# A graph layer with masked attention on one core: a type check inside a product, and residual biases moved into the last step

## What was changed

- The flag is made ahead of the first scores on DVE (step 0). The first masked scores are written into `prob` (the tile of the probabilities) instead of `score`, and their addition (L698) moves from `first_scores` to `first_softmax`, behind DVE's check.
- On PE the type check of step 1 moves from behind the y product to behind its second chunk: 18 of the 27 matmuls stand ahead of it, 9 behind it.
- `residual` can take a part of the tiles. That of group 14 moves from the drain's start into step 15, behind that of group 13. That of group 15 is made in two halves: tiles 0 and 1 in step 15 between the third and the fourth copy of the xw product, tiles 2 and 3 in the drain between the second addition of group 14 and h_low. The first addition of group 15 waits for both.

```diff
+            first_score = prob[:, :, :]
+
             def first_scores():
 
                 first = adj_sb[:, 0:T, :]
                 dve.wait_ge(score_done, 1)
-                dve.scalar_tensor_tensor(out=score[:, :, :], in0=first, scalar=0.0,
+                dve.scalar_tensor_tensor(out=first_score, in0=first, scalar=0.0,
...
+
+            def first_softmax():
+
                 dve.wait_ge(soft, 2)
-                dve.tensor_tensor(offset[:, :, :], score[:, :, :], offset[:, :, :], ALU.add).then_inc(soft, 1)
-
-            def first_softmax():
-
+                dve.tensor_tensor(offset[:, :, :], first_score, offset[:, :, :], ALU.add).then_inc(soft, 1)
...
-            def residual(i, o):
+            def residual(i, o, tiles=slice(0, T)):
...
-                dve.tensor_tensor(x_res[:, s, :, :], x_res[:, s, :, :],
-                                  wo_bias[:, :].unsqueeze(1).broadcast_to((P, T, D)),
+                dve.tensor_tensor(x_res[:, s, tiles, :], x_res[:, s, tiles, :],
+                                  wo_bias[:, :].unsqueeze(1).broadcast_to((P, tiles.stop - tiles.start, D)),
                                   ALU.add).then_inc(x_res_ready, 1)
...
-                    dve.wait_ge(x_res_ready, g + 1)
+                    dve.wait_ge(x_res_ready, g + (2 if o == GROUPS - 1 else 1))
...
+                    edge_flag()
                     first_scores()
-                    edge_flag()
                     dve.wait_ge(bias_ready, AP)
                     general_path()
...
                 if o >= 2:
                     residual(i, o - 2)
+                if o == GROUPS - 1:
+                    residual(i, o - 1)
...
                     xw_copy(i, o, t)
+                    if o == GROUPS - 1 and t == T - 2:
+                        residual(i, o, slice(0, T // 2))
...
-                residual(0, o - 1)
                 softmax_scores(0, o)
                 add_residual(0, o - 1, 0)
                 turn_probs(0, o)
                 add_residual(0, o - 1, 1)
+                residual(0, o, slice(T // 2, T))
                 h_low(0, o)
                 for t in range(2, T):
                     add_residual(0, o - 1, t)
                 softmax_sums(0, o)
-                residual(0, o)
...
-            def y_product(i, o):
+            def y_product(i, o, chunks=range(K)):
...
                 for c, k in in_turn(K, 2 if o == 0 else 1):
+                    if c not in chunks:
+                        continue
...
             def step(i, o):
-                y_product(i, o)
+                if o == 1:
+                    y_product(i, o, range(K - 1))
+                    general_path()
+                    y_product(i, o, (K - 1,))
+                else:
+                    y_product(i, o)
...
                 if o >= 2:
                     out_product(i, o - 2, range(T))
-                else:
-                    general_path()
                 aggregate(i, o - 1)
```

## What the kernel has to compute

```python
adj = dep_type_matrix != 0
dep_emb = dep_emb_table[dep_type_matrix]
hi_t = einsum(h, W1[:384])[:, :, None, :] + einsum(dep_emb, W1[384:]) + W1_b
hj_t = einsum(h, W2[:384])[:, None, :, :] + einsum(dep_emb, W2[384:]) + W2_b
A = softmax(where(adj, sum(hi_t * hj_t, -1), -1e9), axis=2)
h1 = relu(einsum('bij,bjd->bid', A, h) @ gcn_w + gcn_b)
out = layernorm(x + h1 @ Wo_w + Wo_b)
```

## The kernel as it stood

| | us |
|---|---|
| median of 3 runs (lowest, highest) | 387.67 (387.36, 388.64) |
| profiled execution, own time | 388.98 |
| its span, first to last instruction | 386.94 |
| mean granted clock of TensorE | 0.989 |
| PE busy | 373.2 (96%) |
| DVE busy | 315.6 (82%) |
| ACT busy | 140.2 (36%) |
| POOL busy | 25.0 (6%) |
| chain that ended last | PE 91%, DVE 6% |

### One profiled run, no edit

One profiled execution on the slowest core, in us unless ns is written; L12 is line 12 of the kernel. 1 busy time (PEld: TensorE's weight loads), 2 busy tenths in 40 slices (PEclk: granted clock), 3 DMA queues, 4 the chain that ended last, 5 costly groups with the idle time before them and its releaser, 6 DMA issues.

```text
span 386.9 us, 10029 instructions
## 1 busy us (share of the span) xinstructions
PE 373.2 (96%) x3953; PEld 342.8 (89%) x3953; DVE 315.6 (82%) x688; ACT 140.2 (36%) x259; POOL 25.0 (6%) x63
## 2 busy tenths in 40 slices
PE   8999899999999999999999999999999999999890
PEld 7697889999998989999898999989899999989890
DVE  1797879797988979797897979799797979876786
ACT  3473422333443243334433333444324334422213
POOL 0000001001010100101010010101010010101004
PEclk9999899999999999999999999999999999999997
DMA  9999415245324425443532534452352440222204
GB/s 212 229 216 267 93 41 120 88 82 164 84 83 135 113 82 91 153 81 111 125 89 92 108 125 81 142 102 81 114 121 90 81 163 2 88 79 84 81 2 163
DMA packets 60983, 43.14 MB, mean 111 GB/s; under 512 B 42910, under 2 KB 60832, under 8 KB 60960
## 3 DMA queue, kind: packets, MB, share of 16 engines
q1 hardware_dynamic: 60528, 42.23, 43.6%
q10 hardware_dynamic: 432, 0.59, 0.4%
HBM read 30.23 MB, written 12.58 MB: 111 GB/s over the span
## 4 chain that ended last, share of the span: by engine, by line
PE 91%; DVE 6%; issue 1%; POOL 1%; ACT 0%; DVEq 0%; POOLq 0%
PE turn L1026 50%; PE wide L1026 24%; PE ps_score L1092 7%; PE wide L1144 6%; PE wide L970 2%; PE ps_score L937 1%; DVE x_res L742 1%; DVE stats L764 1%; PE turn L1144 1%; DVE y L755 1%; DVE probT L668 1%; PE wide L946 0%; DVE xT_lo L815 0%; PE turn L1171 0%; POOL rstd L366 0%
## 5 line engine op out<-in xcount | busy, mean ns | idle before, releaser
L476 ACT ACTIVATE yT<-wide,u_col 128x512 f32<-128x512 f32 x48 | 33.0, 689 | 105.5 <-PE wide L1026 105.5
L1026 PE MATMUL turn<-gw_hi,xT_hi 128*128 128x386 f32 x192 | 66.7, 347 | 0.0
L1026 PE MATMUL turn<-gw_lo,xT_hi 128*128 128x386 f32 x192 | 65.2, 340 | 0.0
L1026 PE MATMUL turn<-gw_hi,xT_lo 128*128 128x386 f32 x192 | 65.1, 339 | 0.0
L830 DVE TENSOR_TENSOR xw<-turn,xw_bias 128x385 f32<-128x385 f32 x64 | 35.1, 556 | 32.7 <-PE turn L1026 32.1
L1026 PE MATMUL turn<-wo_hi,h_hi 128*128 128x384 f32 x180 | 60.3, 335 | 0.0
L1026 PE MATMUL turn<-wo_hi,h_lo 128*128 128x384 f32 x180 | 60.2, 334 | 0.0
L1026 PE MATMUL turn<-wo_lo,h_hi 128*128 128x384 f32 x180 | 60.2, 334 | 0.0
L1026 PE MATMUL wide<-xT_hi,g_hi 128*128 128x512 f32 x144 | 57.3, 398 | 0.0
L1026 PE MATMUL wide<-xT_lo,g_hi 128*128 128x512 f32 x144 | 57.0, 396 | 0.0
L1026 PE MATMUL wide<-xT_hi,g_lo 128*128 128x512 f32 x144 | 56.8, 395 | 0.0
(11 more groups left out here) (117 smaller groups left out, 548.2 us busy)
## 6 DMA issues: line engine op xcount, KB each, us to landing
x_res<-in_x SPq DMA_DIRECT2D x16, 768.0 KB, 4.7
x_in<-in_x SPq DMA_DIRECT2D x60, 192.0 KB, 4.1
out<-y SPq DMA_DIRECT2D x14, 768.0 KB, 3.6
adj_sb<-in_adj SPq DMA_DIRECT2D x4, 512.0 KB, 9.0
out<-y SPq DMA_DIRECT2D x8, 192.0 KB, 1.9
y<-in_x SPq DMA_DIRECT2D x4, 192.0 KB, 7.9
w_d<-in_L_gnn_W_w ACTq DMA_DIRECT2D x3, 192.0 KB, 3.9
w_d<-in_L_gnn_W_w SPq DMA_DIRECT2D x3, 192.0 KB, 3.7
```

Source lines behind the costliest of these rows:

```text
L476: act.activation(yT[:, c, :], wide[c][:, :], ACT.Identity, bias=u_col[:, c:c + 1]).then_inc(yT_ready, 1)
L1026: mm = pe.matmul(dst, lhs, rhs, start=(k == 0 and n == 0), stop=(k == K - 1 and n == 2))
```

## A guess before measuring

TensorE, busy nearly throughout, was taken to bound the kernel. Terms: 387.67 - 3.31 - 0.67 - 1.40 + 0.15 = 382.4 (381.9 from the profiled execution); forecast 382.2, own range 380.6 to 383.2, whole range to 384.8.

## Timing with the edit

The kernel now needs 1.1% less time.

The changed kernel takes 383.69 us (median of 4 runs, 383.29 to 384.25) against 388.12 for the kernel before beside it: a ratio of 0.9885 (95% interval 0.9852 to 0.9917), or 4.4 us less. On another chip it was 0.9887 (0.9848 to 0.9927). The forecast of 382.2 had the sign right and was 1.5 us too low. The time lies outside the forecast's own range (380.6 to 383.2), inside the whole one (to 384.8), and between the forecast and rival 1 (384.4). The four runs of before fall into two groups (387.36 and 387.67, 388.57 and 388.64), and 388.12 is the middle between them. Beside the experiments the median of before was 387.76 to 388.02; there the changed kernel took 3.9 us less by the medians and 4.4 by the ratio (e5).

The account below looks back on a forecast made before the run.

Parts of the forecast that it names:

- rival 1: Step 1's stop still ends at 40.28, the block coming no sooner; only the tail pays: 384.4 us, chance 0.20.
- Reading of the stop: Step 1's aggregation stops 1.4 us because the instruction block behind the branch's target is held up by loads.
- Part 1: Flag ahead of the first scores in step 0: VectorE's check ends sooner, bringing the softmax chain forward 0.67 us.
- Part 2: TensorE's check inside step 1's product: about 2 us of queued work cover it, so it costs nothing.
- The remaining stop: Step 1's aggregation: the earlier branch gets its block in time, stop 0, gaining 1.40 us; bounds 0 to 2.1.
- The low clock: Behind step 1's stop TensorE ran at 1.2 GHz; without the stop 1.87 us go, not assumed for the median run.
- Part 3: Residual biases of groups 14 and 15 leave the drain for covered places: 1.67 + 1.64, together 3.31 us gained.
- The h_lo charge: Step 1's next product: its third tile waits for the bank h_lo frees; 0.15 us charged with the signal.
- Rival 3: Branch inside step 1's product meets an unloaded block, TensorE stands: 389.8 us; slower from arrival about 39.3; chance 0.03.
- Rival 2: A moved residual bias isn't covered at its new place, half the tail's gain is lost: 383.9 us, chance 0.06.

Follow-up runs that it names:

- e5: The changed kernel unaltered, measured again on another chip: 384.09 us against 388.02 for the kernel before, ratio 0.9887.
- e4: The kernel before with only the two x_res loads (groups 0 and 1) issued later, behind group 3's x load: 386.38 us against 387.76.
- e6: The changed kernel with 16 more matmuls in TensorE's skipped code: 384.47 us against 388.02 for the kernel before.
- e8: The changed kernel without 18 matmuls of TensorE's skipped code: 383.06 us against 388.02 for the kernel before.
- e7: The changed kernel with 48 more matmuls in TensorE's skipped code: 389.03 us against 388.02 for the kernel before.
- e9: The kernel before with only the flag moved ahead of the first scores: 388.72 us against 387.79, ratio 1.0017.
- e11: The changed kernel with only the second of the two x_res loads issued behind group 3's x load: 383.52 us against 387.79 for the kernel before.
- e2: The kernel before with the early flag and TensorE's check inside the product, residual biases unmoved: 386.99 us against 387.76, ratio 0.9989.
- e1: The kernel before with only the moved and halved residual biases: 384.68 us against 387.76, ratio 0.9904.
- e3: The changed kernel with both x_res loads (groups 0 and 1) issued behind group 3's x load: 382.70 us against 387.76 for the kernel before.
- e12: The kernel before with the residual changes, early flag and both x_res loads late, TensorE's check in its old place: 382.45 us, ratio 0.9851.

## Afterwards

### Why the prediction was right and where it was wrong

**Reading of the stop: right.** It was an inference that the stop is a block of instructions held up by the loads. e4 and e6 to e8 show both halves: without the loads there is no stop, and the stop lies at a place in the code that skipped code moves. In the nine traces with a stop (e7's is in the product) it ends 2.3 to 2.6 us behind the start of the packet, as the 2.3 of the prediction had it.

**Part 1, 0.67 us: right in the trace**, 2.32 against 2.99 us. VectorE's reads ran while its two multiplications executed. But where TensorE stands in the stop, it goes on when the block is there and not when it came to the edge, so an earlier aggregation only lengthens the stop. By itself (e9) the gain isn't found in the times.

**Part 2, the check's cover: right.** The flag was read at 32.0, which is 31.2 without the late start-up, and the product has no gap. **The remaining stop: wrong, and this is the step that failed.** The sum took off the whole 1.40 us, a stop of 0, because an earlier request would meet fewer loads ahead of it. In the two traces of the changed kernel 0.78 and 1.18 us were left. The branch ended about 0.5 us sooner (33.4 against 33.8) and the packet came 0.5 sooner; in e6 to e8, with branches that began at 32.0 to 32.3, it came 0.5 to 0.8 sooner than in before. As the traces have it, the argument missed the order of the two: the first load of x_res is issued at 29.2, ahead of either branch, and the packet starts about when that load lands (e11). I had noted that a delay of 4.1 us leaves a stop of 0.8 and dropped it. That 0.78 came so near to it is luck: the delay was no constant (1.8 to 4.8 us), and the front that lay 0.85 later, with the loads issued at the same time, shortened the stop. The terms 0.67 and 1.40 hang together on the stop's end, which moved from 40.28 to 39.84, so in these two executions they gave 0.44 us and not 2.07. e2, which has them alone, is 0.8 faster by the medians, with an interval from 1.6 faster to 0.8 slower than before.

**The low clock: right mechanism, term mis-sized.** Of the 3.27 us of excess, 0.36 are the restart of the aggregation behind a stop, with the clock at 1.00: in the trace after, aggregation to product is 4.25 = 3.11 + 0.78 + 0.36. So the clock's share was 1.51 and not 1.87. e6 says the same: its profiled execution had a clock of 0.59 from 39.9 to 44.1 and took 385.92, its other runs 384.22 to 384.48, 1.5 less. That the median run of before doesn't pay it was right as far as the mean clock tells: of 65 executions of before beside the experiments, 15 have 0.988 or 0.989, as the profiled one (0.989), and took 388.6 to 389.9; 46 have 0.991 or more and took 386.9 to 388.5. The parts by themselves add up to the whole as well as the runs can tell: by the medians 3.1 (e1) and 0.8 (e2) to the 3.9 of e5, by the ratios 3.7 and 0.4 to 4.1 against its 4.4.

**Part 3: right, 3.19 instead of 3.31.** The covers held. Of the difference, 0.11 us are the gap between the last copy and the offset that reads it: 0.59 us from start to start now, where the bias, which didn't depend on the copy, followed after 0.48. The halves take 0.95 and not 0.87 us each, which costs nothing.

**The h_lo charge of 0.15** was not paid, since the product came late anyway (6.60 against 6.56). Without the stop it is there: in e3 the product's first 18 matmuls take 3.38 us, h_lo ends at 44.53, and the next 18 start at 44.68, behind a gap of 0.14 us.

**Rival 1** was nearer for the front than the forecast: TensorE merely stood longer in the stop, and the rival's reason, that all loads were queued before either branch, fits the traces. It left out that the stop still ended 0.4 us sooner. That the time lies in the whole range is owed to the range reaching past this rival.

**Rival 3** did not happen, but e7 made it: 389.03 for a price of 389.8. Its arrival of "about 39.3", from which on the kernel would be slower, doesn't follow from its own numbers: 42.16 + 3.31 - 3.11 - 9 x 0.47 gives 38.1. How near it was could not be seen from the trace. By an estimate from e6 to e8, some 160 instructions more in code that never runs would have done it (the 66 matmuls ahead of the stop and the 9 of the product behind the check are 150, and some for waits), and the change would then have gained nothing, as e7 isn't told from before. **Rival 2** did not happen.

### What to carry to other kernels

A stop that no event ends, behind a taken branch, is a candidate for instruction loading: look for the instruction queue's packet in the DMA view, and for the large loads that were issued shortly before the branch. Moving loads that weren't needed yet gave 1.4 us here by the medians (e4), all rearranging of the check 0.8, which isn't told from none (e2). The length of code that never runs decides where such a stop falls (e6 to e8). A delay that one trace shows has two ends, and it may be counted from the wrong one: here the packet kept to the first load and not to the branch. So ask what was queued ahead of a request before counting on an earlier request to help.

### What the runs showed of the hardware that was not expected

- A branch of 0.37 us became one of 7.72 us when 48 matmuls that never run were added ahead of its target (e7).
- The packet of an instruction block of 16 KB started 0.7 to 0.8 us behind the branch's end where the loads were moved or nearly done (e1, e4, e12), 2.1 us in e3, where the load of x was still moving, and 1.8 to 4.8 us behind it where they were in flight (before, after, e2, e5, e6, e8 to e11). Leaving the first of two loads of 768 KB and moving the second (e11) didn't bring it forward.
- Executions differ in front: that of after lay 0.85 us later than that of before, that of e9 2.6. The loads hardly shift with it (the first load of x_res was issued at 29.2, 29.2 and 29.8), so such a delay shortens the stop behind it (0.78 us in after, none in e9): part of it is free.
